# Per-weight waits at the start, a reordered first scan, gates on VectorE and transposes inside the last projection

**Trace summary.** One profiled execution on the slowest core, in us unless ns is written; L12 is line 12 of the kernel. 1 busy time (PEld: TensorE's weight loads), 2 busy tenths in 40 slices (PEclk: granted clock), 3 DMA queues, 4 the chain that ended last, 5 costly groups with the idle time before them and its releaser, 6 DMA issues.

```text
span 565.7 us, 10087 instructions
## 1 busy us (share of the span) xinstructions
PE 478.8 (85%) x3866; PEld 293.2 (52%) x3866; DVE 441.8 (78%) x884; ACT 269.4 (48%) x417; POOL 311.8 (55%) x232
## 2 busy tenths in 40 slices
PE   3999988999999999999588689787688778687995
PEld 2676777787776767776232234233233323245664
DVE  4578778676769566667965999999899989998753
ACT  1426665555556523656784637343343334320742
POOL 3158301202100011567301998999999999994574
PEclk9999999989899889999985798989989979999998
DMA  7000000000000000000019544354553345100011
GB/s 214 2 0 2 5 1 2 3 2 3 2 2 3 2 0 2 2 0 2 0 28 390 232 206 156 122 223 159 213 222 148 149 166 224 56 2 0 2 37 38
DMA packets 12322, 42.74 MB, mean 76 GB/s; under 512 B 2857, under 2 KB 8754, under 8 KB 10226
## 3 DMA queue, kind: packets, MB, share of 16 engines
q1 hardware_dynamic: 11458, 41.56, 19.2%
q10 hardware_dynamic: 816, 0.53, 0.3%
HBM read 40.78 MB, written 1.31 MB: 74 GB/s over the span
## 4 chain that ended last, share of the span: by engine, by line
PE 41%; DVE 22%; issue 16%; POOL 12%; ACT 6%; DMA 1%; POOLq 0%; ACTq 0%; DVEq 0%
DVE hst L1030 7%; PE bk L441 6%; PE bk L447 6%; PE bk L704 5%; PE bk L690 5%; POOL hC L1101 4%; PE bk L677 3%; DVE xnT L278 3%; PE bk L1172 3%; POOL dBu L1084 3%; DVE dBu L1009 2%; PE bk L665 2%; ACT g L836 2%; PE bk L1120 2%; POOL powers L292 2%
## 5 line engine op out<-in xcount | busy, mean ns | idle before, releaser
L1101 POOL TENSOR_TENSOR hC<-hst,rows 128x1024 f32<-128x1024 f32 x63 | 147.2, 2382 | 3.6 <-DVE hst L1030 3.6
L1030 DVE TENSOR_TENSOR_SCAN hst<-bk,dBu 128x1024 f32<-128x1024 f32 x64 | 144.3, 2275 | 4.5 <-POOL dBu L1084 4.5
L1172 PE MATMUL bk<-hC,ident 128*128 128x512 f32 x256 | 126.7, 629 | 2.8 <-ACT ysb L1251 1.6
L1261 ACT ACTIVATE bk<-delta,aneg 128x1024 f32<-128x1024 f32 x64 | 71.5, 1118 | 108.2 <-DVE hst L1030 108.0
L285 POOL TENSOR_TENSOR veps<-mv,lneps 128x4 f32<-128x4 f32 x24 | 5.7, 239 | 165.4 <-DVE mv L257 165.3
L1172 PEld LDWEIGHTS bk<-hC,ident 128*128 128x128 f32 x256 | 50.7, 201 | 55.9 <-issue 45.0
L514 ACT ACTIVATE rows<-bk 128x512 f32<-128x512 f32 x64 | 38.1, 597 | 63.9 <-PE bk L441 63.9
L1152 PE MATMUL bk<-s,sel 96*128 96x512 bf16 x96 | 32.4, 422 | 38.2 <-DVE dBu L1009 38.1
L560 DVE TENSOR_REDUCE smax<-bk 128x4 f32<-128x512 f32 x64 | 43.6, 682 | 24.6 <-PE bk L677 24.6
L1009 DVE TENSOR_TENSOR dBu<-bk,du 128x1024 f32<-128x1024 f32 x48 | 57.6, 1201 | 6.3 <-PE bk L1152 5.3
L836 ACT COPY g<-bk 128x512 f32<-128x512 f32 x64 | 37.4, 584 | 48.5 <-PE bk L690 47.9
(11 more groups left out here) (172 smaller groups left out, 757.6 us busy)
## 6 DMA issues: line engine op xcount, KB each, us to landing
rows<-c_rows SPq DMA_DIRECT2D x16, 2048.0 KB, 7.1
rows<-c_rows SPq DMA_DIRECT2D x4, 1024.0 KB, 9.6
x<-in_x_dram SPq DMA_DIRECT2D x4, 256.0 KB, 5.0
out_dram<-x SPq DMA_DIRECT2D x4, 256.0 KB, 2.3
wmoe<-in_w_dram ACTq DMA_DIRECT2D x2, 256.0 KB, 5.6
wup<-in_upT_dram SPq DMA_DIRECT2D x1, 256.0 KB
wdn<-in_downT_dram SPq DMA_DIRECT2D x1, 256.0 KB
wproj<-in_in_wT_dram SPq DMA_DIRECT2D x1, 256.0 KB
```

Source lines behind the costliest of these rows:

```text
L1030: nc.vector.tensor_tensor_scan(hst[k % 3][:, :], dA[k % 2][:, :], dBu[k % 3][:, :], 0.0, ALU.mult, ALU.add).then_inc(m2["scan"], 1)
L1101: nc.gpsimd.tensor_tensor(hC[k % 4][:, :], hst[k % 3][:, :], crep[:, k % 12, :], ALU.mult).then_inc(m2["hC"], 1)
L1172: last = nc.tensor.matmul(bk01[:, r * CH:(r + 1) * CH], ident[:, :], hC[k % 4][:, r * CH:(r + 1) * CH], start=(k % NS == 0), stop=(k % NS ...
L1261: nc.scalar.activation(dA[k % 2][:, :], delta[:, i, :], ACT.Exp, scale=aneg[:, h * NS + n:h * NS + n + 1]).then_inc(m2["dA"], 1)
```

**Timings so far.**

- median of 3 runs: 563.32 us
- lowest, highest: 561.24 us, 566.46 us
- the profiled execution: 567.4 us
- its span: 565.7 us
- TensorE busy: 478.8 us (85%)
- VectorE busy: 441.8 us (78%)
- GpSimd busy: 311.8 us (55%)
- ScalarE busy: 269.4 us (48%)
- mean granted TensorE clock: 0.946

**Reference program.**

```python
x = x + 0.5 * moe(layernorm(x))           # gate to 2 of 8 experts; all experts share w1, w2
x = x + window_attention(layernorm(x))    # 16 heads of 8, window 64
x = x + 0.5 * moe(layernorm(x))
x = x + 0.5 * ternary_ffn(layernorm(x))   # ternary weights, RMS-normed inputs, gelu
x = x + mamba(layernorm(x))
x = x + 0.5 * ternary_ffn(layernorm(x))

# moe: the experts are identical, so it is (g1 + g2) * (relu(xs @ w1) @ w2)
# mamba, with D_INNER = 256, D_STATE = 16, DT_RANK = 8, D_CONV = 4:
x_b, res = split(x @ in_proj_w.T + in_proj_b)
x_b = silu(causal_conv(x_b, conv_w) + conv_b)
delta, b, c = split(x_b @ x_proj_w.T, [8, 24])
delta = softplus(delta @ dt_proj_w.T + dt_proj_b)
h[t] = exp(delta[t] * a) * h[t-1] + delta[t] * b[t] * x_b[t]   # for each of 256 x 16 states
y = sum over states of h * c
y = (y + x_b * D) * silu(res)
out = y @ out_proj_w.T + out_proj_b
```

**Patch.**

- Start: the gate, up and down weights have a semaphore each, and TensorE waits for each where it first uses it. Ahead of its first transposes TensorE runs three products of the identity with itself, each 128 by 512, into PSUM banks that are written again later.
- First stage: in the second chunk the norm of the fourth chunk is applied ahead of the last tap of the convolution. The x_proj product for the first half of batch 0 moves behind the last input projection. The copy of its result on ScalarE goes ahead of the third chunk's silu.
- Second stage: the first scan is issued ahead of the second step's input multiply. The x_proj products for batch 1 stand behind the first and second B products instead of ahead of the first and behind the second. The copies and corrections of batch 1's rows follow directly.
- The gate of the first three units: before, ScalarE copied the sum out of PSUM and GpSimd multiplied; now VectorE multiplies from PSUM, after the fourth scan of the next unit.
- GpSimd adds the output bias for both batches before its first step; before, one was added after the first two inputs and the other after the last step.
- End: of the last state multiplies VectorE takes two, before one. The transposes for the last layer's first chunk stand after the fourth of eight token tiles of the last output projection; before, after the projection.

```diff
@@ -460,10 +460,14 @@
                         nc.tensor.matmul(psG[:, 64:66], ones[:, :], asum[:, :], start=True, stop=True)
+                    if f is moe0 and c == 0:
+                        pe.wait_ge(w_gate, 16)
                     for i in range(TPC):
...
                     last.then_inc(f.logit, 1)
+                if f is moe0 and c == 0:
+                    pe.wait_ge(w_up, 16)
                 for k in range(KB):
@@ -472,6 +476,8 @@
                     pe.wait_ge(*psD_free(c))
+                if f is moe0 and c == 0:
+                    pe.wait_ge(w_down, 16)
                 for k in range(KB):
@@ -888,7 +894,7 @@
 
-        def conv_chunk(dve, c, r):
+        def conv_chunk(dve, c, r, norm=None):
             link = stepper(dve, m1["cstep"], c * (DC - 2))
@@ -899,6 +905,8 @@
                     link(last)
+                if norm and k == DC - 2:
+                    n_m1.second(dve, norm)
             last.then_inc(m1["conv"], 1)
@@ -907,8 +915,7 @@
             n_m1.first(dve, 3)
-            conv_chunk(dve, 1, 1)
-            n_m1.second(dve, 3)
+            conv_chunk(dve, 1, 1, norm=3)
             for c in range(2, NC):
@@ -941,8 +948,6 @@
                     transposes(pe, m1, m1["xT"], c + 1)
-                if c + 2 == NC:
-                    x_proj(pe, 0, 0)
 
@@ -978,6 +983,11 @@
 
+        def take_xdbc(act, b):
+            act.wait_ge(m2["xp"], b + 1)
+            act.wait_ge(set_xdbc, 1)
+            nc.scalar.copy(xdbc[b][0:KS3 + RK, :], xp_of[b][0:KS3 + RK, :]).then_inc(m2["xdbc"], 1)
+
         def ssm1_scalar(act):
@@ -986,6 +996,8 @@
                 take_gate(act, c)
+                if c == NC - 1:
+                    take_xdbc(act, 0)
                 if c > 0:
@@ -1009,6 +1021,14 @@
 
+            def gate_sum(i):
+                b, h = UNITS[i]
+                dve.wait_ge(m2["sum"], NS * (i + 1))
+                if i == 0:
+                    dve.wait_ge(m1["g"], NC * HV)
+                nc.vector.tensor_tensor(g[:, h, b * L:(b + 1) * L], bk01[:, :], g[:, h, b * L:(b + 1) * L], ALU.mult
+                                        ).then_inc(m2["yg"], 1)
+
             dve.wait_ge(m2["rest"], 1)
@@ -1018,7 +1038,7 @@
                 i, n = k // NS, k % NS
-                if k + 1 < STEPS:
+                if 0 < k < STEPS - 1:
                     spread_times_du(k + 1)
@@ -1029,12 +1049,16 @@
                                              ALU.mult, ALU.add).then_inc(m2["scan"], 1)
-            last_k = STEPS - 1
+                if k == 0:
+                    spread_times_du(1)
+                if i > 0 and n == 3:
+                    gate_sum(i - 1)
             dve.wait_ge(m2["scan"], STEPS)
-            dve.wait_ge(c_rep[last_k // 4 % 3], 16 * (last_k // 12 + 1))
-            dve.wait_ge(m2["sum"], last_k - 3)
-            nc.vector.tensor_tensor(hC[last_k % 4][:, :], hst[last_k % 3][:, :], crep[:, last_k % 12, :], ALU.mult
-                                    ).then_inc(m2["hClast"], 1)
+            for k in range(STEPS - 2, STEPS):
+                dve.wait_ge(c_rep[k // 4 % 3], 16 * (k // 12 + 1))
+                dve.wait_ge(m2["sum"], k - 3)
+                nc.vector.tensor_tensor(hC[k % 4][:, :], hst[k % 3][:, :], crep[:, k % 12, :], ALU.mult
+                                        ).then_inc(m2["hClast"], 1)
 
@@ -1043,10 +1067,7 @@
             n_ter1.first(dve, 0)
-            dve.wait_ge(m2["sum"], STEPS)
-            last_b, last_h = UNITS[-1]
-            nc.vector.tensor_tensor(g[:, last_h, last_b * L:(last_b + 1) * L], bk01[:, :],
-                                    g[:, last_h, last_b * L:(last_b + 1) * L], ALU.mult).then_inc(m2["yg"], 1)
+            gate_sum(len(UNITS) - 1)
             n_ter1.second(dve, 0)
@@ -1065,12 +1086,6 @@
                                         ).then_inc(m2["du"], 1)
-
-            def gate(i):
-                b, h = UNITS[i]
-                pool.wait_ge(m2["y"], i + 1)
-                nc.gpsimd.tensor_tensor(g[:, h, b * L:(b + 1) * L], ysb[:, :], g[:, h, b * L:(b + 1) * L], ALU.mult
-                                        ).then_inc(m2["yg"], 1)
 
@@ -1084,15 +1099,14 @@
 
+            pool.wait_ge(m1["conv"], NC)
+            for b in range(B):
+                out_bias(b)
             for k in range(STEPS):
...
                     spread_times_du(k + 2)
-                if k == 0:
-                    pool.wait_ge(m2["dBu"], 2)
-                    out_bias(0)
-                if k == STEPS - 1:
-                    out_bias(1)
+                if k == STEPS - 2:
                     break
@@ -1100,8 +1114,6 @@
                                         ).then_inc(m2["hC"], 1)
-                if i > 0 and n == 6:
-                    gate(i - 1)
                 if i < len(UNITS) - 1 and n == 12:
@@ -1130,12 +1142,12 @@
 
+            x_proj(pe, 0, 0)
             x_proj(pe, 0, 1)
...
             take_off(0, 2 * NS, m2["mid"])
-            x_proj(pe, 1, 0)
 
@@ -1160,14 +1172,14 @@
             def add_state(k):
-                if k == STEPS - 1:
-                    pe.wait_ge(m2["hClast"], 1)
+                if k >= STEPS - 2:
+                    pe.wait_ge(m2["hClast"], k - STEPS + 3)
                 else:
...
                 elif k % NS == 0:
-                    pe.wait_ge(m2["y"], k // NS)
+                    pe.wait_ge(m2["yg"], k // NS)
                 for r in range(CPB):
@@ -1178,10 +1190,11 @@
                 spread_B(k)
-                if k == 1:
-                    x_proj(pe, 1, 1)
+                if k < CPB:
+                    x_proj(pe, 1, k)
+                if k == 2:
+                    take_off(1, 4 * NS, m2["hi"])
                 if k == 4:
-                    take_off(1, 4 * NS, m2["hi"])
                     take_off(1, 2 * NS, m2["mid"])
@@ -1194,7 +1207,7 @@
 
-            def out_proj(b):
+            def out_proj(b, between=None):
                 pe.wait_ge(m2["scan"], STEPS - 1 + b)
@@ -1203,20 +1216,17 @@
                                                 skip_group_check=True)
+                    if between and t == TPC - 1:
+                        between()
                 last.then_inc(m2["op"], 1)
...
                 add_state(k)
-            out_proj(1)
+            out_proj(1, lambda: transposes(pe, ter1.ln, ter1.xT, 0))
 
         def ssm2_scalar(act):
-            def take_xdbc(b):
-                act.wait_ge(m2["xp"], b + 1)
-                act.wait_ge(set_xdbc, 1)
-                nc.scalar.copy(xdbc[b][0:KS3 + RK, :], xp_of[b][0:KS3 + RK, :]).then_inc(m2["xdbc"], 1)
-
             def take_hi(b):
@@ -1240,15 +1250,6 @@
                 nc.scalar.activation(delta[:, i, :], z[:, :], ACT.Softplus).then_inc(m2["delta"], 1)
-
-            def take_sum(i):
-                act.wait_ge(m2["sum"], NS * (i + 1))
-                if i > 0:
-                    act.wait_ge(m2["yg"], i)
-                else:
-                    act.wait_ge(m2["dt"], HV)
-                    act.wait_ge(c_out[0], 16)
-                nc.scalar.copy(ysb[:, :], bk01[:, :]).then_inc(m2["y"], 1)
 
@@ -1261,7 +1262,6 @@
 
-            take_xdbc(0)
             take_hi(0)
@@ -1273,19 +1273,16 @@
                 if k == 1:
-                    take_xdbc(1)
+                    take_xdbc(act, 1)
+                    take_hi(1)
                 if k == 2:
-                    take_hi(1)
+                    take_mid(1)
                 if k == 3:
-                    take_mid(1)
-                if k == 4:
                     take_lo(1)
...
                     take_z(3)
-                if i > 0 and n == 4:
-                    take_sum(i - 1)
                 if k == 12:
@@ -1318,9 +1315,6 @@
 
-        first_loads = [
-            (wg[:, :], Wg), (w1s[:, :], w1), (w2s[:, :, :], w2.rearrange("(k p) n -> p k n", p=P)),
-        ]
         loads = [
@@ -1461,8 +1455,9 @@
         def _(act):
-            for dst, src in first_loads:
-                act.dma_start(dst, src).then_inc(w_moe, 16)
+            act.dma_start(wg[:, :], Wg).then_inc(w_gate, 16)
+            act.dma_start(w1s[:, :], w1).then_inc(w_up, 16)
+            act.dma_start(w2s[:, :, :], w2.rearrange("(k p) n -> p k n", p=P)).then_inc(w_down, 16)
             act.preload_act_table(ACT.Exp)
@@ -1490,8 +1485,11 @@
         def _(pe):
-            pe.wait_ge(w_moe, 16 * len(first_loads))
             pe.wait_ge(set_pool, 1)
+            for r in range(3):
+                nc.tensor.matmul(bank[r % 4][:, :].rearrange("p (a k) -> p a k", a=TPC), ident[:, :],
+                                 ident[:, :].rearrange("p (o k) -> p o k", o=1).to_broadcast([P, TPC, P]),
+                                 start=True, stop=True)
             transposes(pe, moe0.ln, moe0.xT, 0)
@@ -1504,7 +1502,6 @@
             ssm2_tensor(pe)
-            transposes(pe, ter1.ln, ter1.xT, 0)
             ffn_tensor(pe, ter1, None, (m2["xupd"], B), lambda c: (m2["xupd"], B))
...
```

(4 more changed lines are left out.)

**Predicted.** TensorE was taken to pace the front, and VectorE to replace GpSimd as the state loop's limit. Front 3, loop 2, lead ahead of it 2 and end 2 made 9 us, from 563.3 to 554.5 us; range 549 to 560 us.

**Outcome.** Faster: a run takes 0.91% less time than it did.

The changed kernel takes 561.18 us (median of 20 runs, 555.65 to 564.29) against 565.35 us (20 runs, 560.64 to 572.16) for the kernel before. The ratio is 0.9909, with a 95% interval of 0.9882 to 0.9937. Some executions show a lower granted clock and a longer time; every ratio in this document leaves them out, so it can differ a little from the ratio of two medians. The medians lie 4.2 us apart, the spans of the two profiled executions 5.0, where 9 were forecast; 561.18 us is outside the stated range. The profiled execution took 562.47 us, its span is 560.7 us.

A forecast was written before the change was run, and what follows sets the result against it.

The forecast's parts named there:

- VectorE becomes the limit at some 50.2 us: State loop, per unit: GpSimd, busy 51.0 us, loses a gate; VectorE, at 48.97, gains about 1.2 and sets the pace.
- The saving in the loop: State loop: moving the gates from GpSimd to VectorE saves about 2 us over three units.
- The other side: State loop: gates and TensorE wait on each other, 4 us beside 1.2 per unit; about 573 us; slower by over 1%: 0.04.
- The lead ahead of the loop: Before the second scan: last input projection and norm no longer wait behind other work; 2 us net.
- The term feared in it: Before the second scan: both products for batch 1's rows still precede the third B product, which VectorE needs; no separate size.
- The front: Kernel start, paced by TensorE: separate weight waits and earlier products raising the granted clock save about 3 us.
- an earlier start: Front: TensorE's first transposes, at 9.07 us though their chunk is complete at 7.98, start 1.1 us sooner.
- shorter up products: Front: the first eight up products, 5.40 us against 3.68 for the second eight, save 1.7 us.
- The end: After the state loop: an earlier closing gate and transposes inside the last projection; about 2 us reach the end.
- The gate of the last unit: End: two state multiplies on VectorE at about 1.2 us each, GpSimd quiet, bring the closing gate some 3 us earlier.
- The transposes inside the last projection: End: they wait for their normalised chunk, so about 2 us of the closing gate's some 3 reach the end.

**Why the prediction was wrong.**

**The main cause: the gate on VectorE, placed after the fourth scan, made the state loop longer.** The state loop is the stretch from the second scan's start to the last scan's end; a unit is 16 of its 64 steps. The gate is the multiply of a finished unit's sum, which moved from ScalarE and GpSimd to VectorE. The forecast had 2 us less for the loop. The traces of the two kernels show 4.3 us more, 201.4 us against 197.1. With the gates alone put back on ScalarE and GpSimd the loop took 196.85 us and the kernel 555.49, ratio 0.9799 against the 0.9909 of the whole change. With the gates left on VectorE but moved ahead of the fourth scan the loop took 196.65 us and the kernel 554.67, ratio 0.9781. The reverse test is weaker: the kernel before with nothing changed but the gates had a loop of 199.38 us, 2.3 more, and a time that can't be told from the kernel before (ratio 1.0026, interval 0.9986 to 1.0066).

**The step that failed is "VectorE becomes the limit at some 50.2 us" for a unit.** The prediction added up the busy time of each engine in a unit and took the larger sum. That holds only if no engine waits for another in a new way. The number itself was right where this was so: with the gate ahead of the scan, it was 50.17 us from gate to gate. With the gate where the change put it, it was 51.75, and 50.80 in the kernel before. The new wait ran through TensorE, which was no limit by its busy time. TensorE stood for 2.80 us until the late gate had read the old sum, then took 3.75 us for the new one at half clock. The B product behind it, the spread row of b that VectorE multiplies next, came 1.46 us late. The half clock alone does no harm: with the gate ahead of the scan two of three such sums took 3.52 and 3.75 us, and VectorE did not wait. The late start and the low clock together cost the 1.46 us.

**The saving in the loop was also too high.** Even with the gates ahead of the scan the loop was only 0.4 us shorter than in the kernel before, not 2. Two full units gained 0.6 us each, but VectorE waited 2.8 us for a B product in the first unit, where the kernel before lost 2.0. The first unit has no gate, and its wait was 1.75 to 2.85 us in the six profiles of kernels with the new order ahead of the loop. Why it differs is not shown.

**The other side was named and priced too high.** The prediction's strongest contrary case was that TensorE would wait for the gate, at 4 us beside the pass itself in each unit. The wait came: 2.80 us on TensorE, and 1.46 us of it reached VectorE. It stood in a case with a chance of 0.04, although the order of the program shows the chain. The gate needs the old sum, the next sum needs the gate, and the next B product stands behind that sum.

**The lead ahead of the loop was larger than said.** The forecast had 2 us net for the stretch from the first convolution to the second scan. It was 4.7, and not by chance: all six profiled executions with the new order took 38.4 us there, and the two with the old order 43.1 and 44.0. Counted from the first convolution, the last chunk's convolution started 2.1 us earlier, the first scan 6.65 and the second 4.7. The term feared in it, the second scan waiting for the third B product, was a wait of 0.70 us. No run takes this stretch apart further.

**The front gave 2.5 us in the profile, near the 3 that were forecast, and by another route.** Forecast were 1.1 us from an earlier start and 1.7 from shorter up products. The transposes started at 7.90 us in place of 9.07. But the kernel before with only its gates moved, whose front is the old one, started them at 8.16, so 1.1 us is more than the separate waits are sure to bring. The up products stayed at 5.38 us, and 1.3 us came from the transposes and gate products instead. In the two kernels with the gates put back or placed early, which have the same front, the up products did take 3.68 us, and the down products began at 14.16 and 14.44. So the size of this term went with the granted clock and not with the code alone. Without the three products of the identity ahead of the first transposes the kernel took 562.42 us against 559.66 with them, but with overlapping intervals, and the profiled spans went the other way (560.2 and 560.8 us).

**The end was right in its sum, wrong in its route, and partly luck.** About 2 us were forecast and 2.3 came from the last scan's end to the end of the kernel. The gate of the last unit, counted from that scan's end, moved from 8.12 us to 6.91, not by 3 us: the last sums, 5.32 us on TensorE behind a projection of 3.84, took over as the limit. The same 6.91 was reached by the old code of the end in the kernel with the gates alone moved, where the state multiply took 2.76 us in place of 5.65. The transposes inside the last projection brought the rest: the last layer's first up product came 12.37 us after the scan's end, against 13.20 in that kernel and 14.38 in the kernel before. What followed differed from profile to profile: this whole tail took 54.1 to 55.8 us with the new end, and 54.0 and 56.4 with the old one.

The sum is then 2.3 (front, as it arrives at the first stage) + 4.7 - 4.3 + 2.3 = 5.0 us, the difference of the spans. The loop missed by 6.3 us, and the lead that was 2.7 larger than forecast hid part of it. Had the loop given the 2 us that were forecast, the gain would have been 11.

Three figures of the prediction are off in themselves. 563.3 less 9 is 554.3, not 554.5. The contrary case comes to 573.9 and not 573. The 51.0 us of a unit are the width of the window in which it was read; from scan to scan the unit is 50.80. None of them decides the outcome.

**What to carry to other kernels.**

Moving work off the busiest engine pays only if the new place also releases its consumers as early as the old one did. Before adding up busy time, follow each PSUM or buffer hand-over through every queue that works in order, and see what stands behind the waiting instruction. Put the instruction that frees an accumulator ahead of the long one beside it, as soon as its input is there: here the same multiply, one scan of 2.28 us earlier, was worth about 4.7 us of loop. A stall on an engine with much idle time is free only while the work queued behind it is still done in time, and that work may run at half clock after the stall.

When stretches of equal code differ by 2 to 7 us between executions, as here, read a term of 2 us from more than one trace before you credit it to the change.

**What the runs showed of the hardware.**

- TensorE's granted clock fell in short stalls. Four 128x512 float32 records of a unit's first sum took 1.88 us at full clock. With the late gate, after waits of 2.46 to 2.80 us with one B product before them, they took 3.37 to 3.75 us in all fifteen cases of five profiled executions (granted clock 0.50 in the one shown). That is 1.2 GHz against 2.4. With a wait of only 0.19 to 0.62 us there, in the three other profiles, they took 1.95 to 3.75 us, in three of nine cases under 2 us. So the short wait did not secure the clock.
- The front's clock differs between executions of the same front: eight up products after the same three first products took 5.38, 5.38, 3.68 and 3.68 us in four profiled executions, the first two of the same kernel. The stretch from the first down product to the first stage, the same code in all, took 246.8 to 254.1 us.
- A VectorE multiply with two SBUF inputs took 5.65 us while GpSimd worked on SBUF tiles beside it, and ended 1.1 us after GpSimd's work did. It took 2.76 us in the kernel with the gates alone moved, again ending 1.1 us after GpSimd's multiplies, and 2.36 us for two of them once GpSimd was idle. The Trainium skill, in "SBUF — State Buffer", section "SBUF: two separate sides", has the pair of ports that both engines share as an exclusive lock, which also holds for a VectorE operation with two SBUF inputs against a GpSimd one that reads SBUF; these times agree. The gate, with one input in PSUM, took 1.20 us with GpSimd busy, as it should by that sentence.
